# Graph layer and attention layer on eight cores: edge sums, pair sums, the order of the work, and matmuls into idle banks

## The diff under test

The column sums of the edge products are no longer kept by GpSimd: for each strip, TensorE multiplies the products with a 128x32 matrix whose first column is ones, four matmuls of 128 columns at the four row groups of bank O. Row 32r of that bank then holds the column sums of tile r, and a matmul with the identity adds the row sums; row 32r + 1 holds ones. ScalarE copies these 128 columns, and one matmul (`lift`) with a matrix of edge weight and bias rows adds both to the bank of the features, in place of GpSimd's addition of the bias and four VectorE instructions. GpSimd adds a pair of key tiles in two parts, each of two heads. The ranks of the scheduler are others, it sees a little more delay between engines, and the final part of the first half is planned 0.5 us later at each hop. The stores of a core's own rows are issued after the last block. Last, wherever the plan has TensorE idle for 0.4 us or more, matmuls of zeros (512 columns, bf16, planned at 0.215 us each) are put into 90% of the pause; they write to a free bank or add zeros to an open one.

```diff
...
-for _name, _n in (("gnn_w", 2 * H), ("gnn_w3", H), ("gnn_bias", H),
+for _name, _n in (("gnn_w", 2 * H), ("gnn_lift", GT * H),
...
+def strip_read(u):
+    g, j = EDGES[u]
+    return ("edge" if j == GT * g + GT - 1 else "col_sum", g, j)
...
 RANKS = {
-    "chunk": (3.3, 1), "cmax": (1.4, 0), "scores": (5.8, 1), "exp": (-0.7, 2), "pv": (5.1, 2), "add_pair": (4.4, 0),
-    "sums": (2.6, 2), "turn_max": (5.2, 1), "max_rows": (1.6, 2), "row_max": (-0.5, 0), "edge": (-0.9, 1), "acc":
-    (4.9, 2), "turn": (-0.2, 0.5), "base": (-0.8, 1), "values": (2.3, 0), "logits": (4.8, 0.5),
+    "chunk": (-7.4, 0.5), "cmax": (1.0, 0), "scores": (5.1, 0), "exp": (-0.2, 0.5), "pv": (5.7, 1), "add_pair": (7.0,
+    0.5), "sums": (8.0, 1), "turn_max": (2.4, 0.5), "max_rows": (-0.5, 0.5), "row_max": (2.0, 1), "edge": (2.8, 1),
+    "acc": (2.4, 1), "turn": (-0.9, 0), "base": (-1.3, 1), "values": (2.2, 0.5), "logits": (3.8, 2),
 }
 CHAIN = ("x1", "rstd", "refine", "xn2", "xn2_b", "norm", "xn2T", "features", "sxT", "keys", "queries", "hi_k", "lo_k",
-         "hi_q", "lo_q", "edge_sum", "nbr", "group", "cols", "v")
+         "hi_q", "lo_q", "col_sum", "edge_total", "edge_turn", "edge_rows", "lift", "nbr", "group", "v")
+FINISH = ("mix_turn", "gate_shift", "gate_exp", "shared", "centred1", "square1", "var1", "rstd1", "normed1", "fx_turn",
+          "fxT", "nonzero", "fc1", "hidden", "hidden_m", "fc2", "fc_out", "back", "centred2", "square2", "var2", "rstd2",
+          "normed2", "out_turn", "foutT", "fout", "out_logits", "out_shift", "out_exp", "result")
...
 def rank_of(name, rank):
     if name[0] in CHAIN:
-        return 0.7
+        return 0.4
...
-            after.append(("add_col",) + EDGES[u - STRIP_RING])
+            after.append(strip_read(u - STRIP_RING))
...
-        add(("bias", g), "POOL", 1.3, [("xn", g), ("xn_b", g), ("gnn_w",)] + before("bias"), rank=0)
...
-        last = EDGES[max(u for u, (of, _) in enumerate(EDGES) if of == g)][1]
-        add(("zero", g), "POOL", 0.6, [("cols", g - 2)] if g > 1 else [], rank=0)
-        add(("cols", g), "PE", 0.9, [("add_col", g, last)], claim="M1", rank=0)
-        add(("edge_sum", g), "DVE", 1.4, [("cols", g), ("bias", g)], free=("cols", g), rank=0)
+        last = EDGES[max(u for u, (of, _) in enumerate(EDGES) if of == g)]
+        summed = [strip_read(u) for u, (of, _) in enumerate(EDGES) if of == g and strip_read(u)[0] == "col_sum"]
+        add(("marks", g), "PE", 0.06, claim="O", rank=0)
+        add(("edge_total", g), "DVE", 0.1, [("edge",) + last], rank=0)
+        add(("edge_turn", g), "PE", 0.3, [("edge_total", g), summed[-1]], rank=0)
+        add(("edge_rows", g), "ACT", 0.3, [("edge_turn", g)], free=("marks", g), rank=0)
+        add(("lift", g), "PE", 0.87, [("edge_rows", g), ("base", g)], rank=0)
...
-        add(("x1", g), "DVE", 2.0, [("group", g), ("edge_sum", g)], free=("base", g), rank=0)
+        add(("x1", g), "DVE", 2.0, [("group", g), ("lift", g)], free=("base", g), rank=0)
...
-        add(("own", g), "SP", 0.6, [("x1", g)], lag=2.0, rank=0.2)
+        add(("own", g), "SP", 0.6, [("x1", g), ("block", len(LOADS) - 1)], lag=2.0, rank=0.9)
...
-        add(("add_col", g, j), "POOL", 0.1 + 0.0022 * (GW - edge_cols(g, j).start), [("edge", g, j), ("zero", g)] + ([("add_col",) + EDGES[u - 1]] if u else []))
+        if strip_read(u)[0] == "col_sum":
+            add(("col_sum", g, j), "PE", 0.06 + 0.0017 * P, [("edge", g, j), ("marks", g)], rank=0.9)
...
-            add(("add_pair", p), "POOL", 0.2 + 0.034 * n, [("exp", 2 * t + 1), ("pv", t - 1)] + ([("add_pair", p - 1)] if p else []),
-                rank=0.5)
+            for hp in range(2):
+                add(("add_pair", p, hp), "POOL", 0.1 + 0.0175 * n, [("exp", 2 * t + hp), ("pv", t - 1)], rank=0.5)
             n = (EQ - first_query(g, k - 1)) // NE
-            after = [("add_pair", p), ("pv", t)] + ([("sums", p - 1)] if p else [])
+            after = [("add_pair", p, 0), ("add_pair", p, 1), ("pv", t)] + ([("sums", p - 1)] if p else [])
             add(("sums", p), "PE", 0.05 + 0.0067 * n, after, rank=3.4 + g)
...
-SLACK = {"PE": 0, "ACT": 0, "DVE": 0, "POOL": 0.0, "SP": 0.0}
+LEAD = {"PE": 0, "ACT": 0, "DVE": 0.1, "POOL": 0.1, "SP": 0.0}
+LAST_LEAD = 0.5
+FILL_US, FILL_FROM, FILL_PART = 0.215, 0.4, 0.9
+SLACK = {"PE": 0, "ACT": 0, "DVE": 0, "POOL": 0.0, "SP": 0.15}
 ANY = ("S0", "S1", "C", "A0", "A1")
 OPENED = {"S0": None, "S1": None, "C": None, "A0": ("nbr", 2), "A1": ("nbr", 3)}
+def fill_target(busy, opened, end, at, open_groups):
+    for bank in ANY:
+        if not busy[bank] and end.get(opened[bank], 0.0) <= at:
+            return bank, opened[bank]
+    return (open_groups[-1], None) if open_groups else (None, None)
...
+        if on == "PE":
+            pause = FILL_PART * (start - clock["PE"]) if start - clock["PE"] >= FILL_FROM else 0.0
+            while pause >= FILL_US:
+                target, before = fill_target(busy, opened, end, clock["PE"], open_groups)
+                if target is None:
+                    break
+                fill = ("fill", fills, target in open_groups)
+                todo[fill] = ("PE", FILL_US, [], None, None, 0.0, 0)
+                order["PE"].append(fill)
+                bank_of[fill], given[fill] = target, before
+                clock["PE"] += FILL_US
+                end[fill] = clock["PE"]
+                pause -= FILL_US
+                fills += 1
+            kind = name[0]
+            if kind == "acc" and name[2] in (0, BLOCKS - 1):
+                (open_groups.append if name[2] == 0 else open_groups.remove)(f"A{name[1] % 2}")
+            if kind == "pv" and TILES[name[1]][1] == 0:
+                open_groups.append("O")
+            if kind == "sums" and TILES[2 * name[1]][1] == GT * TILES[2 * name[1]][0] + GT - 2:
+                open_groups.remove("O")
...
-                both = todo[other][0] == "SP"
-                ready[other] = max(end[a] - (todo[a][5] if both and todo[a][0] == "SP" else 0.0) for a in todo[other][2])
+                to = todo[other][0]
+                late = LEAD[to] + (LAST_LEAD if len(other) > 1 and other[0] in FINISH and other[1] < HALVES - 1 else 0.0)
+                ready[other] = max(end[a] - (todo[a][5] if to == todo[a][0] == "SP" else 0.0) + (late if todo[a][0] != to else 0.0)
+                                   for a in todo[other][2])
...
-        col_sums = sb("col_sums", [P, 2, GW])
+        one_first, mark = sb("one_first", [P, D]), sb("mark", [P, P], BF16)
+        edge_rows = sb("edge_rows", [P, 2, P])
...
                 kind = name[0]
-                if kind == "zero":
-                    g = name[1]
-                    if g > 1:
-                        pool.wait_ge(s["cols"], nth("cols", g - 2))
-                    pool.memset(col_sums[:, g % 2, :], 0.0).then_inc(s["zero"], 1)
-                elif kind == "bias":
-                    g = name[1]
-                    rows = x1[:, tiles(g), :]
-                    pool.wait_ge(s["xn"], nth("xn", g))
-                    pool.wait_ge(s["xn_b"], nth("xn_b", g))
-                    pool.wait_ge(gnn_w_in, 16)
-                    pool.tensor_tensor(rows, rows, w["gnn_bias"].unsqueeze(1).to_broadcast([P, GT, H]), ALU.add
-                                       ).then_inc(s["bias"], 1)
-                elif kind == "add_col":
-                    g, j = name[1:]
-                    u = EDGES.index((g, j))
-                    first = edge_cols(g, j).start + (P if j // GT == g else 0)
-                    pool.wait_ge(s["edge"], nth("edge", g, j))
-                    pool.wait_ge(s["zero"], nth("zero", g))
-                    if u:
-                        pool.wait_ge(s["add_col"], u)
-                    if first == GW:
-                        pool.sem_inc(s["add_col"], 1)
-                        continue
-                    pool.tensor_tensor(col_sums[:, g % 2, first:GW], col_sums[:, g % 2, first:GW],
-                                       strips[:, u % STRIP_RING, first:GW], ALU.add).then_inc(s["add_col"], 1)
-                else:
-                    p = name[1]
-                    g, k = TILES[2 * p + 1]
-                    q0 = first_query(g, k)
-                    total, more = probs[:, 2 * p % PROB_RING, :, q0:EQ], prob_view(2 * p + 1)
-                    pool.wait_ge(s["exp"], nth("exp", 4 * p + 3))
-                    pool.wait_ge(s["pv"], nth("pv", 2 * p))
-                    pool.tensor_tensor(total, total, more, ALU.add).then_inc(s["add_pair"], 1)
+                p, hp = name[1:]
+                g, k = TILES[2 * p + 1]
+                q0 = first_query(g, k)
+                total = probs[:, 2 * p % PROB_RING, 2 * hp:2 * hp + 2, q0:EQ]
+                pool.wait_ge(s["exp"], nth("exp", 4 * p + 2 + hp))
+                pool.wait_ge(s["pv"], nth("pv", 2 * p))
+                pool.tensor_tensor(total, total, prob_view(2 * p + 1, hp), ALU.add).then_inc(s["add_pair"], 1)
...
```

(94 more changed lines are left out.)

## The computation

```python
def gnn(x, adj, weight, bias):                       # x: 2048 x 128, adj: 2048 x 2048
    neighbours = adj @ x
    edges = jnp.einsum('ij,ji->i', adj, adj)[:, None]
    return jnp.concatenate((x, neighbours, edges), axis=1) @ weight + bias

x = x + gnn(layernorm(x), adj, gnn_weight, gnn_bias)
# 4 heads of 32, 4 experts of queries to each, 2048 tokens, causal
sx = heads(layernorm(x)) ; q, k, v = sx @ wq, sx @ wk, sx @ wv
att = softmax(q @ k.T * 32 ** 0.5 + causal) @ v
mixed = sum over experts of att * softmax(att @ gate_w + gate_b)
hn = layernorm(mixed + sx) ; hx = fc2(relu(fc1(hn))) ; f = layernorm(hx + hn)
x = x + f * softmax(f @ fgate_w)
```

## Baseline

| what | value |
|---|---|
| time, median of 2 runs | 273.24 us (272.51 to 273.97) |
| the profiled execution's own time | 272.8 us |
| its span on the slowest core (core 3) | 271.0 us |
| spans of the 8 cores | 262.9 to 271.0 us |
| granted TensorE clock, mean of a core | 0.799 (core 3) to 0.841 |
| TensorE busy | 218.9 us (81%) |
| VectorE busy | 166.9 us (62%) |
| ScalarE busy | 103.4 us (38%) |
| GpSimd busy | 89.4 us (33%) |
| DMA | 28.58 MB, all but a little in the first 107 us |

### One profiled run, no edit

The page is one execution under the profiler, slowest core; times in us unless marked ns, Lnnn a source line. Parts: engine busy times, 40 slices in busy tenths (PEclk is TensorE's granted clock), DMA queues, the critical chain, the costliest instruction groups (busy, mean ns, idle before and its releaser), DMA issues.

```text
span 271.0 us, 3804 instructions; the slowest of 8 cores (262.9 to 271.0 us)
## 1 busy us (share of the span) xinstructions
PE 218.9 (81%) x1205; PEld 125.0 (46%) x1205; DVE 166.9 (62%) x440; ACT 103.4 (38%) x228; POOL 89.4 (33%) x75
## 2 busy tenths in 40 slices
PE   5199775698989977999599969999969997998031
PEld 1154331444563443646384635875536453556011
DVE  2679932563889674297989794488994167001734
ACT  2132110026902295035945880154426474420121
POOL 3277782434372343000105111034351655330000
PEclk9669996589999999899689995579995597555555
DMA  6899999959799788000000000000000000000000
GB/s 132 275 317 329 332 279 179 324 168 303 237 290 242 265 223 258 4 5 0 1 2 15 2 0 0 2 1 2 0 0 4 0 2 0 12 1 0 0 0 10
DMA packets 12551, 28.58 MB, mean 105 GB/s; under 512 B 1396, under 2 KB 4084, under 8 KB 12532
## 3 DMA queue, kind: packets, MB, share of 16 engines
q1 hardware_dynamic: 12532, 28.34, 35.5%
HBM read 27.94 MB, written 0.26 MB: 104 GB/s over the span
## 4 chain that ended last, share of the span: by engine, by line
PE 52%; DVE 21%; DMA 18%; issue 4%; ACT 2%; SPq 2%; DVEq 0%
PE bank_A L947 11%; DMA blocks<-adj_turned 11%; PE bank_O L1045 7%; DMA strips<-adj_rows 6%; PE bank_O L1054 4%; DVE chunk_max L650 4%; PE bank_A L1032 3%; PE bank_S L1032 3%; PE bank_A L1011 3%; PE bank_S L1011 3%; DVE keys L637 2%; DVE strips L600 2%; DVE newton L569 2%; PE bank_C L1032 2%; PE bank_M L997 1%
## 5 line engine op out<-in xcount | busy, mean ns | idle before, releaser
L947 PE MATMUL bank_A<-blocks,xn 128*128 128x512 f32 x128 | 67.5, 662 | 7.4 <-DMA blocks<-adj_turned 7.4
L548 POOL TENSOR_TENSOR probs<-probs 128x1024 f32<-128x1024 f32 (+2 forms) x20 | 38.5, 1926 | 103.2 <-ACT probs L869 57.6
L539 POOL TENSOR_TENSOR col_sums<-col_sums,strips 128x512 f32<-128x512 f32 (+3 forms) x36 | 42.2, 1174 | 46.8 <-DVE edge_parts L600 45.4
L600 DVE CUSTOM_DVE_ANT_0 strips<-strips,blocks 128x512 f32<-128x512 f32 (+3 forms) x40 | 30.0, 758 | 29.4 <-DMA strips<-adj_rows 29.2
L947 PEld LDWEIGHTS bank_A<-blocks,xn 128*128 128x128 f32 x128 | 25.7, 212 | 33.2 <-issue 21.9
L1045 PE MATMUL bank_O<-probs,v_all 128*32 128x256 f32 (+3 forms) x320 | 27.5, 428 | 0.6 <-ACT probs L869 0.6
L869 ACT ACTIVATE probs<-bank_A 128x512 f32<-128x512 f32 (+3 forms) x33 | 17.7, 543 | 15.2 <-PE bank_A L1032 14.9
L650 DVE TENSOR_REDUCE chunk_max<-bank_S 128x1 f32<-128x512 f32 (+1 forms) x33 | 20.8, 636 | 4.3 <-PE bank_S L1011 4.0
L869 ACT ACTIVATE probs<-bank_S 128x512 f32<-128x512 f32 (+3 forms) x32 | 16.7, 523 | 16.4 <-PE bank_S L1032 16.2
L650 DVE TENSOR_REDUCE chunk_max<-bank_A 128x1 f32<-128x512 f32 (+1 forms) x29 | 17.8, 621 | 4.7 <-PE bank_A L1011 4.6
L838 ACT ACTIVATE keys<-bank_M 32x512 fp32r<-32x512 f32 x32 | 18.8, 589 | 4.3 <-PE bank_M L983 3.8
(11 more groups left out here) (155 smaller groups left out, 329.9 us busy)
## 6 DMA issues: line engine op xcount, KB each, us to landing
blocks<-adj_turned SPq DMA_DIRECT2D x32, 512.0 KB, 10.0
strips<-adj_rows SPq DMA_DIRECT2D x28, 256.0 KB, 10.2
x<-x_tokens SPq DMA_DIRECT2D x4, 256.0 KB, 9.1
strips<-adj_rows SPq DMA_DIRECT2D x4, 192.0 KB, 6.2
pack<-weights SPq DMA_DIRECT2D x1, 653.5 KB, 16.8
strips<-adj_rows SPq DMA_DIRECT2D x4, 128.0 KB, 7.4
strips<-adj_rows SPq DMA_DIRECT2D x4, 64.0 KB, 9.5
pack<-weights SPq DMA_DIRECT2D x1, 256.0 KB, 9.8
```

Source lines behind the costliest of these rows:

```text
L539: pool.tensor_tensor(col_sums[:, g % 2, first:GW], col_sums[:, g % 2, first:GW], strips[:, u % STRIP_RING, first:GW], ALU.add).then_inc(s[ ...
L548: pool.tensor_tensor(total, total, more, ALU.add).then_inc(s["add_pair"], 1)
L600: dve.tensor_tensor_reduce(out=strip, in0=strip, in1=blocks[:, n % BLOCK_RING, j % BLOCK_TILES, cols], scale=1.0, scalar=0.0, op0=ALU.mult ...
L947: last = pe.matmul(bank[:], xn[:, first + j, :], blocks[:, n % BLOCK_RING, j, :], start=i == 0 and j == 0, stop=i == BLOCKS - 1 and j == B ...
```

## A guess before measuring

Transfers bound the kernel to about 107 us, TensorE to 246 us, then a chain of small steps. 273 - 3 (GpSimd freed) - 15 (zeros) + 2 (column sums on TensorE) = 257 us, range 245 to 268 us.

## On the chip

New time over old: 0.904, so faster.

The kernel after the change took 249.5 us (median of 11 runs, 244.3 to 250.56), the kernel before 274.55 us beside it (median of 10 runs). The ratio is 0.904, with a 95% interval of 0.895 to 0.912: about 10% faster. Executions of one kernel fall into faster and slower ones, whose cores in part lose more of their clock (seven of the 11 runs after the change: one core at 247.2 to 248.8 us, mean clock 0.946 to 0.960), and a ratio compares the faster ones alone, so 0.904 is not the quotient of the two medians. The profiled execution of the kernel after took 246.0 us; its slowest core has a span of 244.2 us, the eight cores 241.0 to 244.2 us, with granted clocks of 0.970 to 0.991.

The account below looks back on a forecast made before the run.

Parts of the forecast that it names:

- the clock as the large term: From 155 to 215 us and from 220 to 240 us, 44 us at half clock were worth about 20 us.
- zeros in planned pauses win back 15 us: Matmuls of zeros in TensorE's planned pauses should prevent most falls of the clock, counted as 15 us less.
- the new work at 1 us less: In the sum: 3 us less without GpSimd's column sums, 2 us more for column sums on TensorE.
- Freeing GpSimd saves 3 us, the column sums cost 2 us: Shorter ends of groups 2 and 3 and earlier strips save 3 us; TensorE's column sums show 2 us.
- The estimate of 10 us for 36 tasks: Column sums on TensorE, nearly all before 107 us: half of 0.57 us each, 10 us, of which 2 us show.
- A faster TensorE will wait more for exponentials, pair sums and maxima: At a higher clock TensorE would wait more for other engines, so 15 us was counted, not about 20.
- The end keeps its steps: After 246 us the chain of small steps on several engines stays as it was; no time was counted.
- The way to the slow side: Pauses fall elsewhere, the clock still falls, zeros delay real work: 285 us; slower by over 2% had chance 0.07.

## Review

### Why the prediction was right, and where it was not

The forecast was 257 us with a range of 245 to 268 us, and faster by over 2% at 0.8. The measured 249.5 us (ratio 0.904) lies in the range, on the fast side. The direction held, and so did the clock as the large term. The attribution did not, and errors that partly cancel kept the number in the range.

**The main cause is the new order of the work**: the new ranks and planned delays of the scheduler, and the later place of the own-row stores. Put alone on the old work (column sums on GpSimd, pair sums in one part, no zeros), it took 246.2 us against 272.3 us, ratio 0.903, as much as the whole change. The clock is its larger part: the same 1205 matmul records kept TensorE busy 196.5 us instead of 218.9 us, and it idled 43.1 us instead of 52.1 us. Nearly all of the gain lies between the end of the graph product (119 us) and the last pair sum, a stretch of 125.9 us before and 95.3 us with the new order, at a mean clock of 0.78 and 0.98. In that stretch TensorE idled 9.8 us before and 3.5 us in the new order. That few and short pauses there keep the clock up fits both traces; which rank, which delay or whether the place of the stores does it was not tried.

**The step that failed: "zeros in planned pauses win back 15 us", with the new order at nothing.** The clock was rightly read as the large term: about 44 us at half clock, worth some 20 us. In the finished kernel it is the order that lifts it, and none of the zeros stands between 100 and 200 us there. What zeros give depends on what else keeps the clock up. Below, the new work is the column sums, edge weight and bias on TensorE and the pair sums in two parts. On the old work in the old order the zeros brought 3.2% (262.0 against 270.4 us); on the new work in the old order 7.8% (258.9 against 278.0 us, ratios 0.956 and 1.034); in the new order about 2% (ratios 0.904 and 0.925, each beside its own runs of the kernel before). Zeros and order raise the same clock, so their gains don't add.

**The order was left out of the sum altogether.** It was read as list entries without a price. Taken last, on the new work with zeros, it is worth 5.2% (ratios 0.956 and 0.904), taken alone 9.7%. The profile had a hint: from 155 us TensorE was busy only 3.95 of 5 us while VectorE was busy 4.78 us, and then the clock fell. It is no rule: in the new order TensorE was busy 3.54 of 5 us from 140 us, and the clock stayed at 1.00.

**That the time stayed in the range is partly luck.** The sum had the new work at 1 us less, the zeros at 15 us less and the order at nothing: 0.4%, 5.5% and 0. Added in that sequence, the measured parts are 3.4% more, 7.8% less and 5.2% less. The new work cost more than forecast, and the zeros and the unpriced order gave more.

**"Freeing GpSimd saves 3 us, the column sums cost 2 us" was wrong in sign and size.** Without zeros and in the new order, the new work moved the ratio from 0.903 to 0.925 (the intervals, 0.898 to 0.909 and 0.916 to 0.934, don't overlap); in the old order it made the kernel slower than before, 278.0 against 270.4 us. The estimate of 10 us for 36 tasks was low: TensorE's column sums are busy 14.0 us by the records. In the old order they were hidden as forecast: without zeros the graph product ended at 118.2 us on core 3, at 119.1 us before, and the loss came behind it. In the new order its end moved from 119.8 to 125.8 us on that core, while the stretch to the last pair sum shrank from 95.3 to 90.2 us; the loss there is on the slowest cores, where the clock fell once more (249.8 us at 0.903). Which part of the new work costs this (column sums, edge weight and bias, or pair sums in two parts) was not separated. The whole change, 249.5 us at ratio 0.904, is no faster than the order alone, 246.2 us at 0.903.

**"A faster TensorE will wait more for exponentials, pair sums and maxima" did not happen.** From the end of the graph product to the last pair sum TensorE is busy 90.8 of 91.8 us after the change, and so it still sets the pace there.

**"The end keeps its steps"** held: 26.1 us before, 23.1 us after. The faster matmuls there gave a few microseconds.

**The way to the slow side** (pauses elsewhere than planned, so that the clock falls all the same and the zeros only add work) did not come. Even in the old order the new work with zeros had mean clocks of 0.957 to 0.995 and took 258.9 us. The slow kernel is the one without zeros and without the new order, at ratio 1.034.

Against the Trainium skill: "TensorE: Matmul & The Clock Gate", section "A second HAM failure mode: psum-queue depth-cycling", says that short idle gaps between groups of matmuls can make the clock go up and down. The old order agrees in that the clock fell where the pauses were short, with 0.57 to 0.67 in three of its stretches although TensorE was busy for 56.5 of their 60 us; the new order had short pauses as well and kept 0.98.

### What to carry to other kernels

Where a profile shows TensorE nearly always busy and its clock well under 1.00, price a new order by the clock first: small pauses spread over some microseconds can cost far more than their length. Keep enough matmuls that depend on nothing recent for the stretches in which another engine would be waited for, and judge an order by the clock row of the chip, not by the plan: the scheduler's own planned end for the work of the kernel before was 206.7 us in the old order and 209.7 us in the new one, which ran 26 us faster. Matmuls of zeros are worth trying where the order can't be mended, but their gain (2 to 8% here) and that of an order don't add, so measure each with and without the other; before moving work onto the engine that sets the pace, run the order alone.

### What the hardware showed that was not expected

The clock can stay down for long while TensorE never rests. Windows of the new work in the old order without zeros, core 3:

```profile
150.00:160.00 10.00, 7.51 (x46) 4.70 (x46) 8.22 (x14) 8.88 (x19) 0.14 (x1) 0.85 0.00 0
160.00:200.00 40.00, 40.00 (x201) 23.52 (x199) 21.15 (x36) 8.55 (x17) 7.85 (x8) 0.53 0.00 1
200.00:210.00 10.00, 8.81 (x86) 4.93 (x84) 8.25 (x19) 6.02 (x12) 5.08 (x4) 1.00 0.01 2
```

and core 0 of the same execution, on the same die:

```profile
160.00:200.00 40.00, 38.16 (x312) 21.96 (x311) 29.88 (x57) 15.55 (x33) 16.16 (x15) 0.92 0.00 1
```

On core 3 TensorE was busy 7.51 of 10 us, the clock fell, and then it was busy 40.00 of 40 us at 0.53, which with two levels is 37.6 us at half clock. Core 0 had fallen too, to a mean of 0.64 from 150 to 160 us with TensorE busy 7.80 us, but had a mean of 0.92 over the next 40 us and got through 312 matmul records instead of 201; it ended at 258.4 us, core 3 at 273.6 us. The Trainium skill, in "TensorE: Matmul & The Clock Gate", section "What's actually happening", describes the low clock as the default that activity releases. The fall agrees; unbroken busy records over 40 us, nearly all at half clock, do not fit a prompt release, and the measurement decides. After a single pause of 5.5 us, put into the kernel after the change with the graph product's 128x512 matmuls behind it, the mean clock of the next 9.5 us was 0.76, which is 4.6 us at half clock, estimated from the two levels. What ends such a stretch stays open.

VectorE's product of strip and block (128x512) took 874 ns on average before, 690 ns after the change when GpSimd had nothing to add, and 1134 ns in the new order with GpSimd adding. The Trainium skill, in "SBUF — State Buffer", section "Who interferes with whom", says that a VectorE instruction with two inputs from SBUF contends with a GpSimd instruction that reads SBUF; the three means agree. It cost little in the end: the kernel with the slowest product, 1134 ns, is as fast as the kernel after.
